# An attention and gated feed-forward kernel: high-part terms before low-part terms, filler matmuls taken out, gelus, v and the input norm moved

### Which function is being tuned?

```python
x = L0_attn_x                                  # (16, 512, 128), float32; 16 heads of 8
x = x + layernorm(attention(layernorm(x)))     # qkv, softmax over 512 keys, projection
x = x + layernorm(ffn(layernorm(x)))
# ffn, all ternary weights with a scale for each output channel:
h = silu(tlin(x, w1, s1)) * tlin(x, w2, s2)    # 128 -> 512, "gate" and "up"
h = gelu(tlin(h, h1, sh1))                     # 512 -> 512, the first layer, exact gelu
h = gelu(tlin(h, h2, sh2))                     # 512 -> 512, the second layer
return tlin(h, w3, s3)                         # 512 -> 128
```

### Which lines change?

It takes out both calls of `stay_busy` from the steady iteration. `split_product` now takes all terms with the high part of the activation first and those with the low part last, so that a block can start before the low parts are there. In each of steps 35, 37, 39 and 41 the high terms of a gate and an up block are issued, and their low terms in the step behind. The second layer is spread over steps 4 to 33 instead of 4 to 29; the first layer's blocks take 4, 6, 2 and 6 steps, with none in steps 62 and 63. v of batch b is computed in steps 0 and 1 of its own iteration instead of steps 31 to 34 of the one before. The second gelu of ScalarE moves from step 34 to step 55, next to the first layer's third block; the first stays at step 0, ahead of which v now stands. For that there is a second buffer `pre2`, and `o_group`, `y_post` and `proj_out` get buffers of their own. `projT` is emptied by ScalarE instead of VectorE. The norm of the input moves from steps 57 to 63 to steps 48 to 53.

```diff
 
 FILLS = (
-    [("w3", -3, "act", 1), ("w3T", -3, "dve", 1), ("h2_0", -2, "act", 0), ("xT", 1, "act", 1), ("max1", 0, "act", 1),
-     ("h2_1", -2, "act", 0), ("q", 1, "act", 1), ("proj", -1, "act", 1), ("projT", -1, "dve", 1), ("h2_2", -2, "act", 0),
-     ("k", 1, "act", 1), ("max2", 0, "act", 1), ("h2_3", -2, "act", 0), ("x2T", -1, "act", 0), ("v", 1, "dve", 1)]
+    [("v", 0, "dve", 0), ("w3", -3, "act", 1), ("w3T", -3, "dve", 1), ("xT", 1, "act", 1), ("max1", 0, "act", 1), ("h2_0", -2, "act", 0),
+     ("q", 1, "act", 1), ("proj", -1, "act", 1), ("projT", -1, "act", 1), ("h2_1", -2, "act", 0),
+     ("k", 1, "act", 1), ("max2", 0, "act", 1), ("h2_2", -2, "act", 0), ("x2T", -1, "act", 1), ("h2_3", -2, "act", 0)]
     + [(f"{n}{o}", -1, e, bank) for o in range(HC) for n, e, bank in (("gate", "act", 1), ("up", "dve", 0))]
-    + [("max3", 0, "act", 1), ("h1_0", -1, "act", 0), ("h1_1", -1, "act", 0), ("max0", 1, "act", 1),
-       ("h1_2", -1, "act", 0), ("h1_3", -1, "act", 0)]
+    + [("max3", 0, "act", 1), ("h1_0", -1, "act", 0), ("h1_1", -1, "act", 1), ("h1_2", -1, "act", 0),
+       ("max0", 1, "act", 0), ("h1_3", -1, "act", 1)]
 )
 
-H2_STEPS = [(0, 4, 4), (1, 8, 4), (2, 12, 8), (3, 20, 10)]
-H1_STEPS = [(0, 44, 4), (1, 48, 4), (2, 52, 8), (3, 60, 4)]
+H2_STEPS = [(0, 4, 8), (1, 12, 8), (2, 20, 8), (3, 28, 6)]
+H1_STEPS = [(0, 44, 4), (1, 48, 6), (2, 54, 2), (3, 56, 6)]
 
 MAX_TURNED = {10: 1, 26: 2, 43: 3, 58: 4}
...
-                terms = [(w, xs, u, v) for w, xs in pairs for u, v in ((0, 0), (1, 0), (0, 1))]
+                terms = [(w, xs, u, 0) for w, xs in pairs for u in (0, 1)] + [(w, xs, 0, 1) for w, xs in pairs]
                 n = len(terms)
...
@@ -437,6 +445,13 @@
                 last.then_inc(fill_done, 1)
 
             def fill(b, u):
+                if u in (0, 1) and valid(b):
+                    bank = begin(b, "v") if u == 0 else fill_ps[:, bank_of("v"), :]
+                    for k in (2 * u, 2 * u + 1):
+                        last = split_product(bank[:, P * k:P * k + P],
+                                             [(lambda u: xT[:, u, P * k:P * k + P], lambda v: qkvp[:, v, 2 * C:3 * C])])
+                    if u == 1:
+                        last.then_inc(fill_done, 1)
                 if u == 5 and valid(b - 3):
                     wait(pe, emptied["act"], fill_count(b, "w3", "act"))
                     turn(b, "w3T", lambda k: ffn_out[:, P * k:P * k + P])
@@ -463,46 +478,45 @@
                 if u == 18 and valid(b - 1):
                     wait(pe, emptied["act"], fill_count(b, "proj", "act"))
                     turn(b, "projT", lambda k: proj_out[:, P * k:P * k + P])
-                if 4 <= u < 30 and valid(b - 2):
-                    if u < 8:
-
-                        wait(pe, *((hid_lo_dve, 3 * (b - 2) + u - 2) if u < 6 else (hid_lo_pool, 5 * (b - 2) + u - 2)))
+                if 4 <= u < 34 and valid(b - 2):
+                    if u in (4, 7):
+                        wait(pe, hid_hi_done, 6 * (b - 2) + 5 + (u - 4) // 3)
+                    if u == 9:
+                        wait(pe, hid_lo_dve, 3 * (b - 2) + 3)
+                    if u == 11:
+                        wait(pe, hid_lo_pool, 5 * (b - 2) + 5)
                     hidden(b, "h2", h2T, hid_a, H2_STEPS, u)
-                if 31 <= u < 35 and valid(b + 1):
-                    k = u - 31
-                    bank = begin(b, "v") if k == 0 else fill_ps[:, bank_of("v"), :]
-                    last = split_product(bank[:, P * k:P * k + P],
-                                         [(lambda u: xT[:, u, P * k:P * k + P], lambda v: qkvp[:, v, 2 * C:3 * C])])
-                    if k == NT - 1:
-                        last.then_inc(fill_done, 1)
                 if u == 32 and valid(b - 1):
                     wait(pe, normed[LN_MID], 4 * b)
                     turn(b, "x2T", lambda k: mid_norm[:, k, :])
-                if u == 34 and valid(b - 1):
-                    stay_busy(b, "up0", 6)
                 if 35 <= u < 43 and valid(b - 1):
-                    o = (u - 35) // 2
-                    wait(pe, x2T_split, b)
-                    name, w = (("up", w2T), ("gate", w1T))[u % 2]
-                    split_product(begin(b, f"{name}{o}"), [(lambda u: w[:, u, 0, P * o:P * o + P], lambda v: x2T[:, v, :])]).then_inc(fill_done, 1)
-                if u >= 44 and valid(b - 1):
+                    o, low = (u - 35) // 2, 1 - u % 2
+                    for name, w in (("gate", w1T), ("up", w2T)):
+                        bank = fill_ps[:, bank_of(name + "0"), :] if low else begin(b, f"{name}{o}")
+                        if o == 0:
+                            wait(pe, *((x2T_split, b) if low else (x2_hi_done, b)))
+                        for a in ((2,) if low else (0, 1)):
+                            last = nc.tensor.matmul(bank, w[:, a % 2, 0, P * o:P * o + P], x2T[:, a // 2, :], start=(a == 0), stop=(a == 2))
+                        if low:
+                            last.then_inc(fill_done, 1)
+                if u >= 44 and any(c[1] <= u < c[1] + c[2] for c in H1_STEPS) and valid(b - 1):
                     if u < 47:
-                        wait(pe, hid_lo_pool, 5 * (b - 1) + u - 43)
+                        wait(pe, hid_hi_done, 6 * (b - 1) + u - 42)
+                    if u == 46:
+                        wait(pe, hid_lo_pool, 5 * (b - 1) + 1)
                     if u == 47:
+                        wait(pe, hid_lo_pool, 5 * (b - 1) + 3)
                         wait(pe, hid_lo_dve, 3 * (b - 1) + 1)
                     hidden(b, "h1", h1T, hid_a, H1_STEPS, u)
                 if u < 4 and valid(b - 3):
                     if u == 0:
                         begin(b, "w3")
-                    if u % 2 == 0:
-                        wait(pe, last_lo_done, 2 * (b - 3) + 1 + u // 2)
+                    wait(pe, last_hi_done if u < 2 else last_lo_done, 2 * (b - 3) + 1 + u % 2)
                     last = split_product(fill_ps[:, bank_of("w3"), :], [(lambda u, k=k: w3T[:, u, 0, P * k:P * k + P],
                                                                          lambda v, k=k: hid_b[:, v, k, :]) for k in range(HC)],
                                          (u, 4))
                     if u == 3:
                         last.then_inc(fill_done, 1)
-                if u == 3 and valid(b - 2):
-                    stay_busy(b, "h2_0", 6)
                 if isinstance(b, int):
                     early(b, u)
 
...
                 act.wait_ge(pv_done, 16 * j + 4 * g + 4)
-                wait(act, o_moved, 64 * (4 * j + g))
-                nc.scalar.activation(o_group[:], o_ps[:], ACT.Identity).then_inc(o_emptied, 1)
-
-            def gelu(last):
+                wait(act, o_moved[g % 2], 64 * (2 * j + g // 2))
+                nc.scalar.activation(o_group[:, g % 2, :], o_ps[:], ACT.Identity).then_inc(o_emptied, 1)
+
+            def gelu(last, dst, src):
                 act.wait_ge(emptied["act"], last)
                 for half in (slice(0, 2), slice(2, 4)):
-                    nc.scalar.activation(acts[:, half, :], pre[:, half, :], ACT.Gelu).then_inc(gelu_done, 1)
+                    nc.scalar.activation(dst[:, half, :], src[:, half, :], ACT.Gelu).then_inc(gelu_done, 1)
 
             def empty_h2(b, o):
-                empty(b, f"h2_{o}", pre[:, o, :], scale=sh2[:, o:o + 1])
+                empty(b, f"h2_{o}", pre2[:, o, :], scale=sh2[:, o:o + 1])
 
             def empty_maxima(b, g):
...
 
-                    if valid(b - 3):
-                        wait(act, last_lo_done, 2 * (b - 2))
-                    gelu(fill_count(b - 1, "h1_3", "act"))
...
@@ -618,7 +630,10 @@
                     empty_o(b - 1, 3)
                 if u in (21, 37, 53):
                     empty_o(b, (u - 20) // 16)
-                if u == 7 and valid(b - 2):
+                if u == 11 and valid(b - 2):
+
+                    if valid(b - 3):
+                        wait(act, gelu_done, 4 * (b - 2))
                     empty_h2(b, 0)
                 if u == 8 and valid(b + 1):
...
-                if u in (11, 19, 29) and valid(b - 2):
-                    empty_h2(b, {11: 1, 19: 2, 29: 3}[u])
+                if u == 18 and valid(b - 1):
+                    empty(b, "projT", y_post.rearrange("p k c -> p (k c)"))
                 if u == 24 and valid(b + 1):
                     wait(act, q_split_done, b + 2)
                     empty(b, "k", turned[:], bias=qk_bias[:, 1:2])
                 if u == 32 and valid(b - 1):
                     wait(act, k_split_done, min(b + 2, B) if isinstance(b, int) else b + 2)
                     empty(b, "x2T", turned[:])
-                if u == 34 and valid(b - 2):
-
-                    gelu(fill_count(b, "h2_3", "act"))
-                if u in (34, 37, 39, 41) and valid(b - 1):
-                    o = (u - 34) // 2
-                    if u == 34 and valid(b - 2):
-                        wait(act, gelu_done, 4 * (b - 1))
```

(117 more changed lines are left out.)

### What does the profiler show before the change?

One profiled execution on the slowest core, in us unless ns is written; L12 is line 12 of the kernel. 1 busy time (PEld: TensorE's weight loads), 2 busy tenths in 40 slices (PEclk: granted clock), 3 DMA queues, 4 the chain that ended last, 5 costly groups with the idle time before them and its releaser, 6 DMA issues. The chain is left out here.

```text
span 1496.3 us, 25443 instructions
## 1 busy us (share of the span) xinstructions
PE 1391.3 (93%) x7474; PEld 705.6 (47%) x7474; DVE 1103.9 (74%) x1903; ACT 999.7 (67%) x1670; POOL 498.1 (33%) x633
## 2 busy tenths in 40 slices
PE   7989999999999999999999999999999999999775
PEld 4444444544445454444445454444545444444453
DVE  4868778787968788687878878696878878684431
ACT  0555678677677777777677777767777767767331
POOL 2102224233433423333433423343342333332223
PEclk9999999999999999999999999999999999999988
DMA  5030312112120312112030211212031211200000
GB/s 133 13 58 15 57 18 48 26 40 37 34 37 14 60 18 48 30 36 38 13 57 15 57 22 41 34 33 36 14 60 18 50 28 30 40 19 12 11 0 15
DMA packets 54325, 51.17 MB, mean 34 GB/s; under 512 B 10232, under 2 KB 36216, under 8 KB 54264
## 3 DMA queue, kind: packets, MB, share of 16 engines
q1 hardware_dynamic: 54272, 50.50, 17.8%
HBM read 11.61 MB, written 4.19 MB: 11 GB/s over the span
## 5 line engine op out<-in xcount | busy, mean ns | idle before, releaser
L825 DVE TENSOR_REDUCE maxes<-s_ps 128x2 f32<-128x1024 f32 x506 | 615.3, 1216 | 250.6 <-PE s_ps L539 249.8
L675 ACT ACTIVATE probs<-sT_ps 128x512 f32<-128x512 f32 x1024 | 556.9, 599 | 299.5 <-PE sT_ps L520 297.6
L520 PE MATMUL sT_ps<-q_rows,k_rows 26*128 26x512 f32 x1024 | 278.0, 499 | 12.6 <-ACT probs L675 9.4
L552 PE MATMUL o_ps<-probs,v_cols 128*16 128x512 f32 x2048 | 274.3, 608 | 1.6 <-ACT o_group L586 1.6
L539 PE MATMUL s_ps<-k_rows,q_rows 24*128 24x512 f32 x1012 | 254.2, 498 | 17.5 <-DVE maxes L825 13.6
L520 PEld LDWEIGHTS sT_ps<-q_rows,k_rows 26*128 26x128 f32 x1024 | 103.7, 183 | 336.0 <-issue 192.8
L420 PE MATMUL fill_ps<-hid_a,h1T 128*128 128x512 f32 x768 | 228.4, 424 | 22.6 <-DVE hid_a L713 14.2
L420 PE MATMUL fill_ps<-hid_a,h2T 128*128 128x512 f32 x768 | 229.8, 418 | 4.9 <-ACT pre L579 4.7
L420 PEld LDWEIGHTS fill_ps<-hid_a,h1T 128*128 128x128 f32 x768 | 134.2, 192 | 86.2 <-issue 33.0
L420 PEld LDWEIGHTS fill_ps<-hid_a,h2T 128*128 128x128 f32 x768 | 132.6, 190 | 50.6 <-issue 21.5
L579 ACT ACTIVATE pre<-fill_ps,sh 128x512 f32<-128x512 f32 x128 | 88.0, 688 | 91.8 <-PE fill_ps L420 90.5
(11 more groups left out here) (102 smaller groups left out, 1645.1 us busy)
## 6 DMA issues: line engine op xcount, KB each, us to landing
q_rows<-q_split SPq DMA_DIRECT2D x256, 48.0 KB
k_rows<-k_split SPq DMA_DIRECT2D x256, 48.0 KB
o_chan<-o_group SPq DMA_DIRECT2D x256, 32.0 KB
x_in<-in_L_attn_x SPq DMA_DIRECT2D x16, 256.0 KB, 3.0
x_res<-in_L_attn_x SPq DMA_DIRECT2D x16, 256.0 KB, 3.3
out_x<-y_out SPq DMA_DIRECT2D x16, 256.0 KB, 3.2
q_rows<-max_rows SPq DMA_DIRECT2D x128, 8.0 KB
gated<-in_L_ffn_h_w SPq DMA_DIRECT2D x1, 1024.0 KB, 8.1
```

Of the source, the lines that this page charges most:

```text
L520: nc.tensor.matmul(sT_ps[:, sT_bank(u), :], k_rows[strip, g, P * kt:P * kt + P], q_rows[strip, g, :], start=True, stop=True).then_inc(sT_d ...
L552: last = nc.tensor.matmul(o_ps[32 * i:32 * i + 2 * D, :], v_cols[:, kt, 4 * g + i, :], probs[:, t % 2, i, :], start=(kt == 0), stop=(kt == 3))
L675: nc.scalar.activation(probs[:, t % 2, i, :], sT_ps[:, sT_bank(u), :], ACT.Exp, scale=SCALE).then_inc(exp_done, 1)
L825: nc.vector.reduce_max(maxes[:, g % 2, qt, i:i + 2], banks, AX.X).then_inc(max_done, 1)
```

### How fast was the old version?

| | before |
|---|---|
| median of three runs | 1497.99 us |
| the profiled execution | 1498.16 us, span 1496.3 us |
| granted TensorE clock, mean | 0.978 of full speed |
| TensorE busy | 1391.3 us, 93% |
| VectorE busy | 1103.9 us, 74% |
| ScalarE busy | 999.7 us, 67% |
| GpSimd busy | 498.1 us, 33% |

### What was predicted before the run?

The prediction took TensorE to bound the kernel, busy 82.72 of 85.8 us an iteration. Its terms, 1.4 + 1.0 - 0.3 = 2.1 us, times 15.5 iterations, gave 32 us less: 1466 us, range 1438 to 1496.

### Did it help?

Change in run time: +5.8%.

The changed kernel takes 1582.01 us (median of four runs, 1579.39 to 1587.03) against 1497.99 us before: a ratio of 1.0584, 95% interval 1.056 to 1.0608. It is slower by about 84 us, where 1466 us was forecast. The profiled execution has a span of 1579.3 us and a mean granted clock of 0.942; before it was 1496.3 us and 0.978.

The account below looks back on a forecast made before the run.

Parts of the forecast that it names:

- the gates' chain: Gate and up blocks: little gain expected; VectorE's maximum and up product, then scores; 3.4 us per block, 13.6 for four.
- the strongest way to the other side: Shared-bank chain at the gates costs 1.5 us more per block, 6 us an iteration, about 1559 us; slower given 0.14.
- neither sum: The forecast's two totals: 2.1 us gained an iteration, giving 1466 us; or 93 us lost at the gates, about 1559 us.
- TensorE bounds it, so matmul time taken away should show: Steady iteration: TensorE busy 82.72 of 85.8 us, so removed matmul time should show unless a wait takes its place.
- the 1.4 us that the prediction counted: In front of h2_0: the wait the fillers filled should really go, gaining 1.4 us an iteration.
- The wait on the low part before the first layer, 1 us: First layer: the 0.72 us wait on hid_a's low part and its like should go, about 1 us an iteration.
- it hides there but for 0.3 us: Gelu at step 55: its two table loads of 1.28 us each hide behind twelve matmuls, leaving 0.3 us of cost.

### Why was the prediction wrong?

**The main cause.** The change made the kernel 5.8% slower because it finishes a gate and an up block in one step and begins the next two right behind in the same two PSUM banks. TensorE then stands still, about 1.1 us each time, until the gate block is copied out. With only those blocks put back to one at a time, all else of the change kept, the kernel took 1508.3 us, a ratio of 1.0107 to before instead of 1.0584. With only the pairing put into the kernel before, it took 1617.71 us, 1.0791. At full clock an iteration of the changed kernel is 3.5 us longer than before (88.4 against 84.9 us); the gates, from the first gate matmul to the first matmul of the first layer, are 4.4 us longer (18.36 against 14.00), and the rest of the iteration 0.9 us shorter.

**The step that failed: the gates' chain.** The prediction expected little here: it reckoned 3.4 us a block and 13.6 us for four, as long as before. It followed VectorE: maximum, then up product. In the trace the chain goes through ScalarE. Two exponentials of 1.08 us together come first in its order, then the gate copy of 0.69 us; VectorE's up product of 0.75 us needs that copy and starts behind it; TensorE may then issue the up block, and only behind that the next scores, which start it all again. A block takes 3.71 us, and 4.71 us when the outputs stand between. The stretch takes 18.36 us at full clock. Before, a bank's copy had a whole other block's matmuls to hide behind.

The prediction named the failure of this step as the strongest way to the other side, at 1.5 us a block, 6 us an iteration and about 1559 us in all. Against its 13.6 us the stretch took 4.8 us more, 1.2 a block, so the price was near, but not for the reason given, that VectorE and ScalarE are nearly full there: they are busy 12.31 and 11.02 of 18.36 us. It is the order of the work that costs. That the kernel took 1582 us, and not less than 1559, is due mostly to a term that neither sum had.

**What was not in the sum at all: the clock.** In ten of fourteen gate stretches the stops of about 1.1 us, two or three of them with short bursts between, are followed by the lower clock: eight output matmuls take 1.91 us instead of 1.05, and in one such iteration the gates take 20.39 instead of 18.36 us. In the other four the same stops leave the clock up; what decides between them stays open. The mean granted clock fell from 0.978 to 0.942. Of the 84 us, by an estimate from the iterations' lengths, some 49 are the longer iteration and some 35 the lower clock (14 iterations of 91.06 us on average, 88.4 at full clock; before 85.06 and 84.9). The Trainium skill, "TensorE: Matmul & The Clock Gate", section "A second HAM failure mode: psum-queue depth-cycling", describes small idle gaps between groups of matmuls, from cycling through PSUM banks, that make the clock swing between half and full. This trace agrees in those ten stretches, with the two durations above. The fillers' absence is not the reason: with both groups put back and the blocks still paired, the clock was 0.933 and the kernel took 1623.41 us, a ratio of 1.0855.

**"TensorE bounds it, so matmul time taken away should show": true in small part.** TensorE is busy 82.72 of 85.8 us, but that is an average, and waits under it are small because fillers had been put into them. With the pairing undone, an iteration at full clock takes 85.7 us with the twelve filler matmuls and 85.1 us without: of the 3.1 us taken out, 0.6 us shows, and a lower clock (0.965 against 0.973 in the profiled executions) takes it back, so that the times are the same (1.0107 and 1.0096). Where the fillers ahead of the gates stood, TensorE now waits 1.74 us for the low part of x2 (27.8 us over the whole kernel). In the stretch of the second layer VectorE is busy 35.64 of 38.51 us, and with the pairing undone that stretch was as long as before (38.49 us). Leaving out 2.5 us of VectorE's reciprocals there shortened it by 1.3 us; leaving out twelve matmuls, 1.9 us of TensorE, shortened it by 0.35 us.

So the 1.4 us that the prediction counted for the wait in front of the second layer's first block were mostly not to be had with the blocks put back: 0.6 us for both groups of fillers together. In the changed kernel itself the gain was there and was covered up. Its gates start on the high part of x2, its second-layer stretch takes 37.20 us, 1.3 less, and the last product with v takes 0.4 us less: 1.7 us together, of which no run tells how much belongs to that wait.

**The wait on the low part before the first layer, 1 us, went only behind slow gates.** In the changed kernel TensorE's waits in front of first-layer matmuls fell from 22.6 to 9.6 us over the whole kernel, 0.8 us in each of 16 iterations. With the gate and up blocks put back to one at a time they were 19.0 us, 0.2 us an iteration less than before: it was the slow gates more than the new order of terms that had given the subtraction its time.

**The gelu.** The change moves a gelu from the gates to step 55, in the first layer. That this relieves the gates is right: with single blocks they take 12.81 instead of 14.00 us. That it hides there but for 0.3 us is not: the first layer's stretch grew from 25.42 to 27.21 us in the same kernel, of which 1.1 us is two waits of TensorE behind ScalarE's gelu and its table loads. It was moved more than removed. All together, the change without the pairing has an iteration of 85.1 us at full clock, as before, and loses its 1% mostly through a lower clock (0.965 against 0.978).

### What carries over to other kernels?

Before two blocks share a bank back to back, follow the whole loop from one block's last matmul to the next one's first through each engine's instruction order, with what stands ahead of the copy there; the copy's own duration is a small part (0.69 of 3.71 us here). Where TensorE is 96% busy with fillers among it, part of the fillers is waits with another name: find in each stretch which engine is really full before counting their time as a gain. Here 0.6 of 3.1 us came out with the blocks single. And a stop of about 1 us that comes several times in a row on TensorE may be paid for once more in the clock, here with some 35 us on top of 49.

### What did the runs show of the hardware?

Filler matmuls directly ahead of the stops did not keep the clock up: with them the paired kernel had 0.933, without them 0.942, and its time grew from a ratio of 1.0584 to 1.0855. With the pairing undone the fillers did raise it a little, to 0.973 from 0.965, and cost 0.6 us an iteration at full clock, so that the time stayed the same. Undoing the pairing, fillers or not, raised it by 0.02 to 0.04.

A stop of TensorE is not always followed by the lower clock. All fourteen gate stretches of the changed kernel have the stops of about 1.1 us one behind another; ten were followed by it and four were not. In the kernel before, a single wait of 0.73 us was once followed by eight output matmuls at 1.91 instead of 1.05 us. No run here shows what decides.
